# A depthwise convolution pair with group norms: border rows, statistics and a third crossed half are reordered

### Which function is being tuned?

```python
# x: (4, 96, 128, 128) fp32; w1 (96,1,1,1), w3 (96,1,3,3), w5 (96,1,5,5), alpha (4); w (1,1,3,3), b (1)
def _gn(v, G=32, eps=1e-05):                  # group norm, 3 channels to a group
    g = v.reshape(B_, G, C_ // G, H_, W_)
    m = mean(g, (2, 3, 4)); s = var(g, (2, 3, 4))
    return ((g - m) / sqrt(s + eps)).reshape(v.shape)

def L0(x):                                    # depthwise, weights of each channel
    return alpha[0] * x + alpha[1] * conv(x, w1) + alpha[2] * conv(x, w3) + alpha[3] * conv(x, w5)

def L1(x):                                    # one 3x3 kernel for all channels, and a bias
    return conv(x, w) + b

x = x + L0(_gn(x))
x = x + L1(_gn(x))
```

### What was edited?

- `NCROSS` goes from 2 to 3: the crossed half of Y's third channel is also copied by ACT and added by POOL. ACT's copy of it stands in the next period, between the root and X's normalization.
- On SP the border rows of Y go out ahead of the band's load, are spread ahead of the first store or load and are read back after it. Those of the last unit are issued by ACT.
- On DVE the variance follows the deviations with one operation between them instead of two statistics; Y's statistics come ahead of the evacuation of Y's first channel. PE makes the product of the means at part 1 instead of 5 and that of the variances at part 7 instead of 12.
- At the start, the weights are loaded in contiguous rows, the bands are saved pair by pair as they are needed, units 1 to 3 are loaded one by one, X's first border rows go out ahead of the loads of pair 1, POOL instead of DVE makes the small selector rows for the border weights, and PE makes these weights in a PSUM bank of their own before the first convolution. Statistics of the first four products are taken for one unit each.

```diff
-    NCROSS = 2
+    NCROSS = 3
...
+        def q_of(s, i):
+
+            if s == Y:
+                return i + 3
+            return i if i < 3 else i + 1
+
+        def unit_of(s, n):
+
+            i = n - 3 if s == Y else n if n < 3 else n - 1
+            return i if 0 <= i < NU and q_of(s, i) == n else None
...
             def load_band(i):
 
+                m = i // 2
+                sp.wait_ge(k_out if m else k_first_out, 32 * max(m, 1))
...
             sp.wait_ge(k_step, 14)
-            save_windows(slice(0, 2 * CG), k_first_out)
-            save_windows(slice(2 * CG, NK), k_out)
-            sp.wait_ge(k_first_out, 16)
+            save_pair(0, k_first_out)
+            save_runs(slice(C, NK), C, k_last_out)
             load_band(0)
-            sp.wait_ge(k_out, 16)
-            load_band(1)
+            for b in range(NB):
+                load_unit(sp, 1, b, x_unit_in[0])
+            edges_out(sp, X, 0)
+            sp.wait_ge(k_last_out, 16)
             win = diag_dram[C:NK, :, :]
             for rows in HALVES:
                 sp.dma_start(band3[rows, :], bass.AP(win.tensor, win.offset + (R // WIN - 1) * NM,
                                                      [[RUN, WIN], [-NM, R // WIN], [1, R * NM]])).then_inc(band3_in, 16)
-            for b in range(NB):
-                load_pair(sp, 1, b)
-            edges_out(sp, X, 0)
+            load_band(1)
             edges_spread(sp, X, 0)
+            save_pair(1, k_out)
             edges_in(sp, X, 0)
             sp.wait_ge(halo_ones, 1)
+            for b in range(NB):
+                load_unit(sp, 3, b, x_unit_in[2])
...
                 y = j - LAG
                 if 1 <= j < NU:
                     edges_in(sp, X, j)
+                if 0 <= y < LAST:
+                    edges_out(sp, Y, y)
                 if 1 <= j < LAST:
                     load_band(j + 1)
-                if y >= 0:
-                    edges_out(sp, Y, y)
+                if j % 2 == 0 and 2 <= j < NU - 2:
+                    save_pair(j // 2 + 1, k_out)
+                if 0 <= y < LAST:
+                    edges_spread(sp, Y, y)
                 in_and_out(j, (0,))
-                if y >= 0:
-                    edges_spread(sp, Y, y)
-                in_and_out(j, (1, 2))
-                if y >= 0:
+                if 0 <= y < LAST:
                     edges_in(sp, Y, y)
+                in_and_out(j, (1,))
                 if j + 1 < NU:
                     edges_out(sp, X, j + 1)
-                in_and_out(j, (3,))
+                in_and_out(j, (2,))
                 if j + 1 < NU:
                     edges_spread(sp, X, j + 1)
+                in_and_out(j, (3,))
...
+            def conv(s, i, c, only=None, statistics=None, mean_at=1, var_at=7):
...
-                    if statistics is not None and n == 5:
+                    if statistics is not None and n == mean_at:
                         mean_product(statistics)
-                    if statistics is not None and n == 12:
+                    if statistics is not None and n == var_at:
                         var_product(statistics)
...
             for i in range(PERIODS):
                 if i == 0:
-                    conv(X, i, 0, "hi")
+                    for c in range(CG):
+                        conv(X, i, c, "hi")
                     mean_product(1)
-                    conv(X, i, 1, "hi")
+                    conv(X, i, 0, "lo")
                     var_product(1)
-                    halo_weights()
-                    conv(X, i, 0, "lo")
-                    conv(X, i, 1, "lo")
+                    for c in range(1, CG):
+                        conv(X, i, c, "lo")
                     pe.wait_ge(halo_w_ready, 9)
+                    mean_product(2)
+                    for c in range(CG):
+                        edge(X, i, c)
+                    var_product(2)
+                elif i == 1:
+                    conv(X, i, 0)
+                    conv(X, i, 1)
+                    mean_product(3)
                     conv(X, i, 2)
+                    var_product(3)
                     for c in range(CG):
                         edge(X, i, c)
                 elif i < NU:
-                    conv(X, i, 0, None, i + 1)
+                    conv(X, i, 0, None, i + 2 if i > 2 else None)
                     conv(X, i, 1)
                     edge(X, i, 0)
                     edge(X, i, 1)
                     conv(X, i, 2)
                     edge(X, i, 2)
-                elif i == NU:
-                    mean_product(i + 1)
-                    var_product(i + 1)
                 if i >= LAG:
-                    conv(Y, i - LAG, 0)
+                    conv(Y, i - LAG, 0, None, i + 2 if i == LAG or i == NU else None, 0, 5)
                     conv(Y, i - LAG, 1)
-                    edge(Y, i - LAG, 0)
+                    if i - LAG < LAST:
+                        edge(Y, i - LAG, 0)
                     conv(Y, i - LAG, 2)
+                    if i - LAG == LAST:
+                        edge(Y, i - LAG, 0)
                     edge(Y, i - LAG, 1)
                     edge(Y, i - LAG, 2)
...
+            for j in range(2, NU + 1):
                 y = j - LAG
-                root(j + 1)
+                root(j + 2)
+                if y >= 1 and NCROSS == CG:
+                    cross_over(y - 1, CG - 1)
                 if j + 1 < NU:
-                    normalize(X, j + 1, j + 1, 0)
-                normalize(Y, j - 1, j + 1, NB, (0, 1), j < NU)
-                if y >= 0 and j < NU:
+                    normalize(X, j + 1)
+                    normalize(Y, j - 1, (0, 1, 2))
                     cross_over(y, 0)
-                normalize(Y, j - 1, j + 1, NB, (2, 3), j < NU)
-                if j == NU:
+                    normalize(Y, j - 1, (3,))
+                    cross_over(y, 1)
+                else:
+                    normalize(Y, j - 1, both=j < NU)
                     cross_over(y, 0)
-                if y >= 0:
                     cross_over(y, 1)
+            for c in range(2, NCROSS):
+                cross_over(LAST - 1, c)
+            edges_out(act, Y, LAST)
+            edges_spread(act, Y, LAST)
+            edges_in(act, Y, LAST)
...
+            for i in range(3, PERIODS):
+                y = i - LAG
+                evacuate(Y, y - 1, 1)
+                if i <= NU:
+                    deviations(i + 2)
+                evacuate(Y, y - 1, 2, (0,))
+                if i <= NU:
+                    affine(i + 2)
                 if i == NU:
-                    whole_part(Y, LAST, NU + 1, NB)
+                    whole_part(Y, LAST)
                     low_split(Y, LAST)
+                evacuate(Y, y - 1, 2, (1, 2))
+                if i + 2 < NU:
+                    x_stats_of_all(i + 2)
                 if i < NU:
-                    if i == 0:
-                        dve.wait_ge(halo_w_ready, 1)
                     for c in range(CG):
                         evacuate(X, i, c)
-                if i >= LAG:
-                    evacuate(Y, i - LAG, 0)
-                if i < NU:
                     y_stats(i)
+                evacuate(Y, y, 0)
             evacuate(Y, LAST, 1)
             evacuate(Y, LAST, 2)
...
             low_split(X, 0)
             low_part(X, 1)
-            for j in range(1, NU + 1):
+            low_part(X, 2)
+            low_part(Y, 0)
+            for j in range(2, NU + 1):
                 y = j - LAG
                 if j + 1 < NU:
                     low_part(X, j + 1)
-                if j < NU:
-                    low_part(Y, j - 1, (0, 1))
-                    if y >= 0:
-                        cross_add(y, 0)
-                    low_part(Y, j - 1, (2, 3))
+                    low_part(Y, j - 1, (0, 1, 2))
+                    cross_add(y, 0)
+                    low_part(Y, j - 1, (3,))
                 else:
-                    low_split(Y, LAST)
+                    if j < NU:
+                        low_part(Y, j - 1)
+                    else:
+                        low_split(Y, LAST)
                     cross_add(y, 0)
-                if y >= 0:
-                    cross_add(y, 1)
+                for c in range(1, NCROSS):
+                    cross_add(y, c)
             for c in range(NCROSS):
                 cross_add(LAST, c)
...
```

More of the change, by code:

```diff
@@ L132, in preact_conv_stack @@
         x_first_in = [sem(f"x_first_in{b}") for b in range(NB)]
-        x_second_in = sem("x_second_in")
+        x_unit_in = [sem(f"x_unit_in{n}") for n in range(1, 4)]
         x_in = [sem(f"x_in{r}") for r in range(NX)]
@@ L508, in root, with normalize @@
                 nc.scalar.activation(std[:, :], var[:, :], ACT.Sqrt, bias=eps_t[:, 0:1]).then_inc(std_done, 1)
-            def normalize(s, i, n, at, batches=range(NB), both=True):
+            def normalize(s, i, batches=range(NB), both=True):
+                n = q_of(s, i)
+                at = NB * s
```

(109 more changed lines are left out.)

109 lines of the change are left out of this document (39 added, 70 removed).

### What did one profiled run look like?

The page is one execution under the profiler, slowest core; times in us unless marked ns, Lnnn a source line. Parts: engine busy times, 40 slices in busy tenths (PEclk is TensorE's granted clock), DMA queues, the critical chain, the costliest instruction groups (busy, mean ns, idle before and its releaser), DMA issues.

```text
span 455.0 us, 12402 instructions
## 1 busy us (share of the span) xinstructions
PE 319.9 (70%) x5176; PEld 275.4 (61%) x5176; DVE 340.8 (75%) x716; ACT 283.2 (62%) x341; POOL 237.4 (52%) x165
## 2 busy tenths in 40 slices
PE   2074365988887868967887879696878788855740
PEld 2053164887686757866686859494858687844520
DVE  4793679689797959896979888896979958687302
ACT  0317029695959575958596968787695978353210
POOL 4025008484748464848466665756484857443211
PEclk9999569799899989999899989998999989988755
DMA  5987391529767695669675968596853285108355
GB/s 136 275 205 168 116 230 44 139 58 214 170 184 210 176 226 162 185 187 207 183 204 172 224 176 231 152 219 160 219 158 93 65 229 166 28 2 219 92 144 139
DMA packets 115304, 74.66 MB, mean 164 GB/s; under 512 B 5351, under 2 KB 110703, under 8 KB 115247
## 3 DMA queue, kind: packets, MB, share of 16 engines
q1 hardware_dynamic: 108623, 70.71, 60.5%
q10 hardware_dynamic: 6624, 3.15, 3.0%
HBM read 46.35 MB, written 32.74 MB: 174 GB/s over the span
## 4 chain that ended last, share of the span: by engine, by line
SPq 26%; DVE 23%; DMA 21%; PE 11%; ACT 10%; issue 4%; POOL 3%; DVEq 0%
PE ps L363 11%; DVE stats L603 10%; DVE xt L651 10%; SPq L253 8%; DMA tap_scratch<-edge_scratch 6%; ACT gnX L528 5%; ACT gn_f L527 4%; DMA edge_scratch<-gnX 4%; DMA haloY<-tap_scratch 4%; SPq L226 4%; DMA edge_scratch<-gnY 3%; SPq L228 3%; SPq L288 3%; DMA diag_scratch<-diag 3%; SPq L240 2%
## 5 line engine op out<-in xcount | busy, mean ns | idle before, releaser
L651 DVE SCALAR_TENSOR_TENSOR xt<-ps,unscale,xt 64x512 f32<-64x512 f32 (+1 forms) x224 | 166.2, 748 | 73.4 <-PE ps L363 70.5
L363 PE MATMUL ps<-gnX,band 64*64 64x512 f16 x2880 | 186.9, 398 | 9.3 <-ACT gnX L528 6.5
L363 PEld LDWEIGHTS ps<-gnX,band 64*64 64x64 f16 x2880 | 162.2, 188 | 18.0 <-issue 12.5
L834 POOL TENSOR_TENSOR gnX<-gn_f,gnX 128x768 f16<-128x768 f32 x60 | 92.6, 1544 | 120.3 <-ACT gnX L528 120.3
L527 ACT ACTIVATE gn_f<-xt,g_add,g_mul 128x768 f32<-128x768 f32 x120 | 122.1, 1017 | 17.5 <-DVE g_add L641 17.2
L603 DVE BATCH_NORM_STATS2 stats<-xt 128x6 f32<-128x384 f32 x256 | 122.1, 545 | 8.1 <-DMA xt<-in_x_dram 8.0
L363 PE MATMUL ps<-gnY,band 64*64 64x512 f16 x1728 | 115.7, 414 | 0.0
L834 POOL TENSOR_TENSOR gnY<-gn_f,gnY 128x768 f16<-128x768 f32 x60 | 92.6, 1544 | 27.1 <-ACT gnY L528 25.5
L363 PEld LDWEIGHTS ps<-gnY,band 64*64 64x64 f16 x1728 | 96.3, 190 | 13.4 <-issue 10.4
L537 ACT ACTIVATE cross<-ps,unscale 64x512 f32<-64x512 f32 x64 | 43.7, 682 | 41.6 <-PE ps L363 40.6
L528 ACT ACTIVATE gnX<-xt,g_add,g_mul 128x768 f16<-128x768 f32 x64 | 64.7, 1015 | 1.1 <-DVE g_add L641 1.1
(11 more groups left out here) (75 smaller groups left out, 84.2 us busy)
## 6 DMA issues: line engine op xcount, KB each, us to landing
xt<-in_x_dram SPq DMA_DIRECT2D x56, 384.0 KB, 5.8
out_dram<-xt SPq DMA_DIRECT2D x56, 384.0 KB, 4.7
band<-diag_scratch SPq DMA_DIRECT2D x48, 160.0 KB, 3.0
tap_scratch<-edge_scratch SPq DMA_DIRECT2D x16, 246.9 KB, 4.5
haloX<-tap_scratch SPq DMA_DIRECT2D x32, 123.4 KB
xt<-in_x_dram ACTq DMA_DIRECT2D x12, 192.0 KB, 7.4
out_dram<-xt SPq DMA_DIRECT2D x12, 192.0 KB, 2.9
haloX<-tap_scratch SPq DMA_DIRECT2D x32, 61.7 KB
```

The source lines that it names most:

```text
L363: mm = nc.tensor.matmul(ps[to, c, half, :], weights(rows, half), moving(rows, half), start=first, stop=last)
L651: ev = nc.vector.scalar_tensor_tensor(out=here, in0=ps[frm, c, half, :].rearrange("h (b w) -> h b w", b=NB), scalar=unscale[rows, at:at + ...
L834: nc.gpsimd.tensor_tensor(gn_lo[s][:, i % 2, :, b, :, PAD:PAD + W].rearrange("p e c w -> p c e w"), gn_f[:, f_slot(s, i, b), :, :, :], gn_ ...
```

### How long did it take before?

| what | value |
|---|---|
| median of 3 runs | 457.8 us (457.72 to 458.26) |
| the profiled execution's own time | 456.87 us |
| its span | 455.0 us |
| PE / PE loads busy | 319.9 us (70%) / 275.4 us (61%) |
| DVE busy | 340.8 us (75%) |
| ACT busy | 283.2 us (62%) |
| POOL busy | 237.4 us (52%) |
| HBM traffic | 46.35 MB read, 32.74 MB written |

### Did it help?

The edit saved 5.7% of the run time.

The changed kernel takes 431.67 us (median of 4 runs, 429.85 to 433.64) against 458.03 us of the kernel before beside it. The ratio is 0.9426, with a 95% interval of 0.9381 to 0.947: 26 us less.

What follows compares the result with a forecast made beforehand. A ring of waits was taken to set the middle's period, with PE's 18.9 us of work and the PSUM bank order holding afterwards. 457.8 - 17 - 6 - 5 = 430 us, leaned to 434, range 417 to 453 in 8 of 10 cases.

Steps and rivals of the forecast that it cites:

- leaned back by 4 us: Whole kernel: from the summed 430 us the forecast moved to 434, as freed waits rarely come back whole.
- The middle, forecast 17 us: Even middle: attacking two waits gives back 1 to 1.5 us per period, over 14 periods about 17 us.
- the two waits: Each middle period: ACT waits 3.5 us for the variance, PE's loads 2.5 us for Y's border rows.
- What holds the period afterwards: Middle, after the waits shrink: PE's own 18.9 us of work and the order of the PSUM banks hold.
- The third crossed half: Each period: DVE loses two 0.75 us operations, ACT gains two of 0.68, POOL one of 1.27; worth little by itself.
- The start, forecast 6 us: From 40 to 50 us: X's first border rows go ahead of the eight loads, 6 us back.
- The end, forecast 5 us: From 430 to 440 us: ACT instead of SP issues Y's last border rows, 5 us back.
- The other side: Middle: copies lengthen each period by 1.36 us, 19 us more, less 11 at the ends, 466 us; slower 0.10.

### Why was the prediction right, and where it missed?

The main cause of the gain of 26 us (458.03 to 431.67 us) is a pair: SP's new order, in which Y's border rows go out ahead of the band and stores (and X's one store or load sooner), and the variance is made ahead of X's statistics on DVE, with its products earlier on PE. The two in the kernel before, with nothing else of the change, give 437.83 us, a ratio of 0.9521 (0.9476 to 0.9566), where the whole change gives 0.9426 (0.9381 to 0.947): 22 of 26 us. In the profiles, one execution each, split into start, middle and end at two roots of ACT 14 periods apart, the rest of the change makes the start 4.7 us and the end 5.6 us shorter than with the pair alone, and the middle 5.8 us longer.

- **The time.** 434 us was forecast within 417 to 453, and 431.67 us measured, against 458.03 before. The forecast took 17, 6 and 5 us off three parts of the span and then leaned back by 4 us, as freed waits rarely come back whole. The middle did come back whole; start and end were over-sized, and that the 4 us covered part of this is luck.
- **The middle, forecast 17 us: right, 18.0 us.** The period fell from 23.3 to 22.0 us. Both waits that were named shrank: ACT's for the variance from 45.9 to 19.7 us between 100 and 400 us, the weight loads' for Y's border rows from 27.9 to 16.1. That the size fits so well is partly chance: the pair alone took 23.8 us off the middle, and the rest of the change gave some back.
- **How the two waits add was missed.** The forecast added 3.5 us of ACT's waits and 2.5 us of the weight loads' per period (the second is 27.9 us over 11 waits; over the 12.8 periods of the window it is 2.2) and took a part of each, as if each order brought its own share. SP's order alone in the kernel before takes only 3.2 us off the middle; statistics and SP's order together take 23.8. In the changed kernel, Y's rows put back late cost the whole gain (458.74 us, ratio 0.9976), and the statistics put back late cost more than half of it (446.27 us, ratio 0.9715). With the statistics late and the rows early the middle takes 322.6 us with three crossed halves moved and 323.1 with two, so the third half does not explain this. The fourth case, statistics early and rows late with two halves moved, was not run. With the rows put back late PE's granted clock was lower too (0.90 instead of 0.98 between 200 and 300 us), and of the 27 us that this cost an estimated 11 at most may be the clock.
- **Where the time went.** PE executes in one fixed order, so time won at one wait can be spent at the next. With the rows early alone, its wait for them fell from 23.4 to 1.0 us between 100 and 400 us, while its wait for the variance product grew from 27.3 to 39.3 us and that for ACT's crossed copies from 1.0 to 9.4. The growth of 12.0 us is about what DVE's two small operations between means and variance grew by, from 12.9 to 25.8 us. They fell beside operations of POOL more often, and ended with them. Had they kept their time, an estimated 13 of 300 us could have shown with the rows early alone; no run moved them apart. So the runs show that the pair is worth more than its parts here, and not that it must be. With the statistics early and the rows late, in the changed kernel, PE's wait for the rows was 50.2 us where it was 23.4 before the change.
- **What holds the period afterwards was missed.** It was said to be PE's own 18.9 us and the order of the PSUM banks. The banks it is, but through DVE: with the two orders alone in the kernel before, DVE works 92.77 of the 100 us from 200 to 300 us, and PE waits 26.5 us of 300 for it. In the changed kernel DVE works 86.85 of 100 us and no single wait leads: PE waits 17.3 us for X's border rows, 13.2 for Y's, 10.0 for DVE's emptying of the banks and 9.4 for the variance product.
- **The third crossed half, forecast to be worth little by itself: right in the total, with another mechanism.** Put back on DVE it gives 435.88 us, ratio 0.9488 (0.9423 to 0.9552), which can't be told from the whole change. In single profiles the middle is 3.7 us shorter without the move and the end 4.5 us longer. Without the move DVE adds this half of unit 13 only after 6.9 us of normalization of the last unit, and SP's store and the next border rows wait for it: the store goes 10.0 us behind the last root instead of 3.3.
- **The start, forecast 6 us: over-sized, 4.0 us.** X's first border rows reach PE 10 us sooner (38.70 instead of 48.95 us), but the root for unit 3 comes only 4.0 us sooner, at 80.44 us, after 14.17 us of idle ACT. PE now makes the first of its two products behind the whole of X's convolution of unit 2, at 77.56 us. That this took what is missing is read from the trace and was not tried.
- **The end, forecast 5 us: the term that failed, 1.2 us.** ACT was to send the last border rows ahead of SP's stores. They were ready at 397.8 us, when DVE's last low part ended, but ACT's queue has its copies of unit 14 first, and the first DMA went at 403.60 us. With that DMA moved up behind the first of these copies it went at 400.05 us, the end shrank from 43.1 to 39.2 us, and the median to 429.17 us. So the 5 us were there. SP's new order alone, with SP still the issuer, ends in 39.1 us as well.
- **The other side, forecast at 466 us** with the third copy lengthening each period and the stores waiting for its addition, did not come: in single profiles the middle differs by the 3.7 us above. A trace of it is there: PE's waits for border rows of X and Y between 100 and 400 us are 17.3 and 13.2 us with the half moved and 11.3 and 4.5 us with it back on DVE.

The Trainium skill's page "DMA: Bandwidth & Descriptors", section "Rules for kernel authors", says to issue a DMA early, compute, and wait late. These runs agree, with a condition: for the chain of three DMAs (out, spread, in) that SP issues in one fixed order, early means ahead of whatever SP waits for. With SP's order of before in the changed kernel, and with it these DMAs of Y behind the band and the stores, it took 458.74 instead of 431.67 us.

### What carries over to other kernels?

When two waits alternate in a fixed order of matmuls, don't add their shares: removing one can move its time to the other, as here, where only both together shortened the period by much. Judge each by putting it back, or by both alone, and not by one alone. Look also at what an engine's small operations run beside after the change: two of DVE's took twice as long in all because they fell beside POOL's. A short transfer that the last stage needs belongs ahead of anything that its issuing engine waits for; moving it to another engine helped here only as far as that engine's own queue was free (1.2 us, and 5.1 with the first DMA ahead of the copies of two more channels).

### What did the runs show of the hardware?

A small operation of DVE that reads two operands from SBUF ended together with the operation of POOL beside which it fell. The deviations and their squares (128x32 f32) take 0.20 us where POOL is idle. In the kernel before, 14 of 26 between 100 and 400 us took longer, up to 1.26 us, and with SP's order alone 22 of 26, up to 1.57 us; each of these ended within 0.07 us of the end of a tensor_tensor operation of POOL. In the changed kernel the two together took 20.3 us, where 26 times 0.20 would be 5.2: an estimated 1.2 us per period on the way to the variance that moving them or POOL's addition might give back. No run tried it.

PE's granted clock differs between kernels with nearly the same busy share. Between 200 and 300 us the changed kernel has PE busy 81.60 us at 0.98 of full speed; with Y's border rows late it is busy 79.72 us at 0.90, so some of the stretch was run at the lower of the two levels, 1.2 GHz. PE had waited for the rows 11 times between 100 and 400 us, 50.2 us in all, the longest 7.1 us. Busy time per matmul over 100 to 400 us rises from 248.31 / 4,231 = 58.7 ns to 244.37 / 3,998 = 61.1 ns. Over 323 matmuls and 14 periods that is an estimated 11 of the 22 us by which this middle is longer, and at most that, as PE is not always what the others wait for. The length of the single waits does not explain it alone: with the statistics late no wait of a matmul was over 3.5 us (37.1 us in 17, for ACT's copies), and the clock was 0.90 between 100 and 200 us as well. What tells the two apart stays open.

The Trainium skill's page "TensorE: Matmul & The Clock Gate", section "What's actually happening", says that the throttled state is the default and activity releases it. These rows agree only in part: with Y's border rows late the clock was 0.88, 0.90 and 0.93 in the three stretches of 100 us and PE waited 50.2 us for the rows in them, but the kernel before, whose PE waited 50.7 us for the rows and the variance product, had 0.97 in all three. The main result is free of it: 58.7 ns per matmul before (240.32 us / 4,096) and after, and 59.0 and 59.3 ns with SP's order alone and with both orders in the kernel before.
